# Shorter node tail and table stage in a four-layer gated graph network: gathered table without biases, destination terms made in pieces, sums cleared in rounds

## What was changed

- The gathered table holds only D and B terms, without biases. VectorE and ScalarE copy it in turns, two tiles at a time, into the free `rows` buffers. The relu of the nodes works in place, with a first chunk split in two, each relu ahead of the table copy that it stands beside.
- The destination terms (E, with the D, E and C biases) are made in the next layer's block: four tiles before its first group, then three tiles behind each of the first seven groups, in banks that the sums leave free.
- The A terms are made a tile a round on TensorE, in the same banks, instead of at once at the start. The B bias enters as bias times `den` (`lift`).
- `acc` is cleared 128 columns a round, the last layer adds `h` to `x` there on VectorE instead of on GpSimd. The node work after the last group covers 64 columns instead of 192.
- The edge statistics are aggregated last, and their scale and shift are worked out at the next layer's start. The first four groups' gathers read the indices directly.
- TensorE gets `unread` matmuls, whose result is not used, between the last sums and the table.

```diff
...
+PIECES = [(0, CH // 2), (CH // 2, CH)] + [(c * CH, min((c + 1) * CH, NP)) for c in range(1, NCH)]
+TILE_PAIRS = (NT + 1) // 2
+BUSY = 3
+PIECE_TILES = 3
+DST_PIECES = (NT - TC) // PIECE_TILES
...
+        self.stage = rows[:].rearrange("p u q f -> p (u q) f")
...
     def tensor(self, pe):
...
+        for p in range(TILE_PAIRS):
+            pe.wait_ge(self.ready, p + 1 if p < 2 else p // 2 + 2)
+            if p >= len(self.ps):
+                pe.wait_ge(self.s_by_scalar if p % 2 else self.s_by_vector, (p - len(self.ps)) // 2 + 1)
+            for i, j in enumerate(self.tiles(p)):
+                n = nodes_in(j)
+                last = pe.matmul(self.ps[p % len(self.ps)][0:n, 2 * i * P:2 * (i + 1) * P], self.k.h[:, j * P:j * P + n], self.weights,
+                                 start=True, stop=True)
+            last.then_inc(self.s_pair, 1)
...
+    def vector(self, dve, p):
+        staged, bank = self.of_pair(dve, p)
+        dve.tensor_copy(staged, bank).then_inc(self.s_by_vector, 1)
+
+    def scalar(self, act, p):
+        staged, bank = self.of_pair(act, p)
+        act.activation(staged, bank, ACT.Copy).then_inc(self.s_by_scalar, 1)
...
+class DstTerms:
...
+    def biases(self, pe):
+
+        for n, part in enumerate((0, 2, 3)):
+            last = pe.matmul(self.ps_bias[:, 0:P], self.k.ones[0:1, :], self.rows[:, part * P:(part + 1) * P], start=n == 0, stop=n == 2)
+        last.then_inc(self.s_bias_sum, 1)
+
...
+    def first_product(self, pe):
+        for j in range(TC):
+            last = pe.matmul(self.scatter.ps[0][:, j * P:(j + 1) * P], self.k.h[:, j * P:(j + 1) * P], self.weights, start=True, stop=True)
+        last.then_inc(self.s_made, 1)
...
+    def first_terms(self, dve):
+        dve.wait_ge(self.s_made, 1)
+        dve.tensor_tensor(self.stage[:, 0:TC, :], self.scatter.ps[0][:].rearrange("p (j f) -> p j f", f=P),
+                          self.bias[:].unsqueeze(1).broadcast_to([P, TC, P]), ALU.add).then_inc(self.s_first, 1)
...
+    def first_store(self, sp):
+        sp.wait_ge(self.s_first, 1)
+        sp.dma_start(self.k.dram["t_dst"][0:CH, :].rearrange("(j p) f -> p j f", p=P), self.stage[:, 0:TC, :]).then_inc(self.s_first_stored, 16)
+        sp.wait_ge(self.s_first_stored, 16)
...
+    def product(self, pe, p, two):
+
+        for i, j in enumerate(self.tiles(p)):
+            n = nodes_in(j)
+            pe.matmul(self.part(two, i, n), self.k.h[:, j * P:j * P + n], self.weights, start=True, stop=True)
...
+    def terms(self, dve, p, done):
...
+        last = dve.tensor_tensor(self.stage[:, at.start:at.start + full, :], bank[:, 2 * W:2 * W + full * P].rearrange("p (j f) -> p j f", f=P),
+                                 self.bias[:].unsqueeze(1).broadcast_to([P, full, P]), ALU.add)
...
 class NodeTiles:
...
+    def product(self, pe, two, at, n):
+
+        pe.matmul(self.own(two, n), mat(self.k, LAYER_MATS + 5 * self.layer + 3), self.k.h[:, at], start=True, stop=True)
...
+    def lift(self, dve, i, at, n):
+
+        wait(dve, self.s_fresh, i)
+        dve.scalar_tensor_tensor(out=self.part[:, 0:n], in0=self.k.acc[:, 1, at], scalar=col(self.k, B_COLS + self.layer), in1=self.k.acc[:, 0, at],
+                                 op0=ALU.mult, op1=ALU.add).then_inc(self.s_lifted, 1)
...
+    def last_product(self, pe, bank):
+
+        pe.matmul(bank[:, 0:P + REST], mat(self.k, LAYER_MATS + 5 * self.layer + 3), self.k.h[:, EARLY * P:NP], start=True, stop=True).then_inc(self.s_own, 1)
+
+    def clear(self, dve, at):
+        n = at.stop - at.start if isinstance(at, slice) else P
+        dve.tensor_scalar(self.k.acc[:, :, at], self.k.ones[:, 0:n].unsqueeze(1).broadcast_to([P, 2, n]), 0.0, None, ALU.mult)
...
+    def finish(self, dve, i, at, n, own):
...
+        dve.scalar_tensor_tensor(out=self.fresh[:, at], in0=own, scalar=col(self.k, LAYER_COLS + 5 * self.layer), in1=self.part[:, 0:n],
+                                 op0=ALU.add, op1=ALU.add).then_inc(self.s_fresh, 1)
...
+def gather_rounds(pool, k, table, rows, idx, s_idx, s_seen, s_rows, s_free):
...
+        ahead = isinstance(r, int) and r == 0
+        if not ahead:
+            pool.wait_ge(s_idx, j.g - U + 1)
+            pool.sem_inc(s_seen, 1)
+        for q in range(T):
+            source = k.src[:, u * T + q:u * T + q + 1] if ahead else idx[:, u * T + q:u * T + q + 1]
+            pool.indirect_dma_start(out=rows[:, u, q, :], out_offset=None, in_=table,
+                                    in_offset=bass.IndirectOffsetOnAxis(ap=source, axis=0)).then_inc(s_rows[u], 16)
...
         def _(pool):
-            gather_rows(pool, k, t, k.dram["t256"], rows, idx, s_idx, s_seen, s_rows, s_gated)
-            if final:
-                for c in range(NCH):
-                    pool.tensor_tensor(chunk(k.x, c), chunk(k.x, c), chunk(k.h, c), ALU.add).then_inc(s_xh, 1)
+            gather_rounds(pool, k, k.dram["t256"], rows, idx, s_idx, s_seen, s_rows, s_gated)
...
+                sp.wait_ge(s_bias, 16)
+            else:
+                load_edges(At(0, 0))
+                dst.first_store(sp)
+                for u in range(U):
+                    load_window(At(0, u))
+                    if u + 1 < U:
+                        load_edges(At(0, u + 1))
...
+                    if dst is not None and j.exists and isinstance(r, int) and j.g == DST_PIECES + 1:
+                        dst.store(sp, DST_PIECES - 1)
+                        dst.all_stored(sp)
+                    load_window(ahead)
...
+                if dst is not None and isinstance(r, int) and 2 <= j.g <= DST_PIECES:
+                    dst.store(sp, j.g - 2)
...
+            if layer:
+                act.activation(std[:, 1:2], k.edge_moments[:, 1:2], ACT.Sqrt, bias=k.ln_eps[:]).then_inc(s_edge_std, 1)
+            act.activation(loaded[:], k.ln_eps[:], ACT.Sigmoid)
+            if layer:
+                act.wait_ge(s_edge_terms, 1)
+            turned(At(0, 0))
             relu_of(At(0, 0))
-            turned(At(0, 0))
+            turned(At(0, 1))
             relu_of(At(0, 1))
-            turned(At(0, 1))
-            nodes.kept(act, early_banks)
...
-            for c in range(NCH):
-                act.activation(chunk(nodes.ah, c), chunk(nodes.fresh, c), ACT.Relu, bias=shift_node[:], scale=scale_node[:]).then_inc(s_lift, 1)
+            for i, (a, b) in enumerate(PIECES):
+                act.activation(nodes.fresh[:, a:b], nodes.fresh[:, a:b], ACT.Relu, bias=shift_node[:], scale=scale_node[:]).then_inc(s_lift, 1)
+                if not final and i >= 3:
+                    table.scalar(act, 2 * (i - 3) + 1)
             if not final:
-                act.wait_ge(s_mom, 2)
-                act.activation(std[:, 1:2], moments[:, 1, 1:2], ACT.Sqrt, bias=k.ln_eps[:]).then_inc(s_std, 1)
+                table.scalar(act, TILE_PAIRS - 2)
...
-            def sums(j):
+            def sums(j, own=None, n=P):
+
                 if not j.exists:
                     return
+                wait(pe, scatter.s_acc, j.g - 1)
+                if own is not None:
+                    nodes.product(pe, j.two, own, n)
+                if dst is not None and isinstance(j.round, int) and j.g < DST_PIECES:
+                    dst.product(pe, j.g, j.two)
                 pe.wait_ge(s_gated, j.g + 1)
-                scatter.tensor(pe, j, [[(q, values[:, j.two, q, :]) for q in range(T)] for values in (gated, sig)])
+                pe.wait_ge(scatter.s_oh, j.g + 1)
+                scatter.products(pe, scatter.ps[j.two], j.slot,
+                                 [[(q, values[:, j.two, q, :]) for q in range(T)] for values in (gated, sig)]).then_inc(scatter.s_sum, 1)
+
...
-            if not final:
-                if layer == 0:
-                    pe.wait_ge(s_bias, 16)
-                table.biases(pe)
+            if dst is not None:
+                dst.biases(pe)
+                dst.first_product(pe)
             pe.wait_ge(s_blank, 2)
-            embed(At(0, 0))
             turn(At(0, 0))
-            embed(At(0, 1))
+            if embeds:
+                embed(At(0, 0))
+                embed(At(0, 1))
             turn(At(0, 1))
-            nodes.products(pe, early_banks)
-            pe.wait_ge(nodes.s_ah, NCH)
-            if not final:
-                pe.wait_ge(table.s_bias, 1)
             edge_terms(At(0, 0))
-
-            def step(r, u):
+            if dst is not None:
+                pe.wait_ge(dst.s_first, 1)
+                pe.wait_ge(dst.s_bias, 1)
+
...
+            def step_with_nodes(r, u):
+                step(r, u, nodes.columns(r - LAG) if u == U - 1 else None)
+
+            for r in range(LAG):
+                for u in range(U):
+                    step(r, u)
+            with pe.Fori(LAG, R - 1) as r:
+                for u in range(U):
+                    step_with_nodes(r, u)
+            for u in range(U):
+                step_with_nodes(R - 1, u)
+            pe.wait_ge(s_new, G - 1)
```

(132 more changed lines are left out.)

227 lines of the change are left out of this document (140 added, 87 removed).

## The computation

```python
for l in range(4):
    h_in, e_in = (h, e)
    Ah = h @ Aw[l] + Ab[l]; Bh = h @ Bw[l] + Bb[l]
    Dh = h @ Dw[l] + Db[l]; Eh = h @ Ew[l] + Eb[l]
    Ce = e @ Cw[l] + Cb[l]
    e_new = Dh[src] + Eh[dst] + Ce
    sigma = sigmoid(e_new)
    num = segment_sum(sigma * Bh[src], dst)
    den = segment_sum(sigma, dst)
    h_new = _bn(Ah + num / (den + 1e-06), gh[l], bh[l])   # statistics over the nodes
    h = h_in + relu(h_new)
    e = e_in + relu(_bn(e_new, ge[l], be[l]))             # statistics over the edges
```

## The kernel as it stood

| what | value |
|---|---|
| time, median of 3 (lowest, highest) | 3382.67 us (3372.82, 3383.26) |
| the profiled execution, its own time | 3385.48 us |
| its span in the trace | 3382.7 us |
| TensorE, share busy | 86% |
| GpSimd, share busy | 65% |
| VectorE, share busy | 67% |
| ScalarE, share busy | 49% |
| mean granted TensorE clock | 0.942 of full |
| gathers of the gated layers | 1664, first at 1045.0 us, last at 3351.0 us |

### Its profile

The page is one execution under the profiler, slowest core; times in us unless marked ns, Lnnn a source line. Parts: engine busy times, 40 slices in busy tenths (PEclk is TensorE's granted clock), DMA queues, the critical chain, the costliest instruction groups (busy, mean ns, idle before and its releaser), DMA issues. The chain is left out here.

```text
span 3382.7 us, 76845 instructions
## 1 busy us (share of the span) xinstructions
PE 2913.8 (86%) x19027; PEld 2427.2 (72%) x19027; DVE 2265.8 (67%) x5500; ACT 1653.4 (49%) x3142; POOL 2204.8 (65%) x2173
## 2 busy tenths in 40 slices
PE   5999998799987888887899999888888887878886
PEld 3777776344455888787688888777787766877775
DVE  6988887672334565555677777767676776666666
ACT  4988887685752222223344444344343334444443
POOL 5777777132214777775577777377777746777775
PEclk9999999898997999999899999989999988898987
DMA  3444443000005776675899999788888858878784
GB/s 123 129 125 121 125 124 109 1 0 1 10 28 161 218 216 212 212 214 160 266 325 325 322 325 324 236 258 264 257 264 256 260 185 274 260 258 262 257 259 158
DMA packets 432233, 666.69 MB, mean 197 GB/s; under 512 B 70790, under 2 KB 206152, under 8 KB 431897
## 3 DMA queue, kind: packets, MB, share of 16 engines
q1 hardware_dynamic: 338970, 420.29, 37.2%
q0 software_dynamic: 93184, 245.50, 25.2%
HBM read 533.99 MB, written 131.53 MB: 197 GB/s over the span
## 5 line engine op out<-in xcount | busy, mean ns | idle before, releaser
L890 POOL DMA_INDIRECT g_in_rows<-t,g_in_idx x1664 | 1662.3, 999 | 673.1 <-issue 462.4
L2695 ACT ACTIVATE g_in_sig<-g_in_new 128x512 f32<-128x512 f32 x416 | 262.5, 631 | 1187.6 <-DVE g_in_new L2868 1172.4
L2739 PE MATMUL g_in_new<-g_in_dst_rows,g_in_onehot_t 128*128 128x256 f32 x1664 | 545.3, 411 | 92.5 <-ACT g_in_onehot_t L2682 86.4
L2868 DVE TENSOR_TENSOR g_in_new<-g_in_new,g_in_rows 128x512 f32<-128x512 f32 x416 | 286.2, 688 | 309.0 <-DMA g_in_rows<-t,g_in_idx 278.1
L1506 POOL DMA_INDIRECT e_in_rows<-t,all_src x416 | 406.8, 978 | 128.0 <-issue 127.4
L964 PE MATMUL g_in_sum<-g_in_onehot,g_in_sig 128*128 128x64 f32 x3328 | 450.1, 279 | 0.0
L964 PE MATMUL g_in_sum<-g_in_onehot,g_in_gated 128*128 128x64 f32 x3328 | 431.3, 274 | 11.2 <-DVE gated_in_acc L991 11.2
L2742 PEld LDWEIGHTS g_in_new<-all_mats,g_in_e 128*128 128x128 f32 x2496 | 402.6, 203 | 38.9
L964 PEld LDWEIGHTS g_in_sum<-g_in_onehot,g_in_gated 128*128 128x128 f32 x3328 | 418.8, 198 | 12.3 <-DVE g_in_gated L2872 11.9
L964 PEld LDWEIGHTS g_in_sum<-g_in_onehot,g_in_sig 128*128 128x128 f32 x3328 | 415.5, 196 | 0.0
L2742 PE MATMUL g_in_new<-all_mats,g_in_e 128*128 128x128 f32 x2496 | 402.5, 286 | 0.0
(11 more groups left out here) (249 smaller groups left out, 4771.2 us busy)
## 6 DMA issues: line engine op xcount, KB each, us to landing
g_in_new_in<-new SPq DMA_DIRECT2D x416, 256.0 KB
new<-g_in_new_t SPq DMA_DIRECT2D x312, 256.0 KB
g_in_e_in<-in_attr_t SPq DMA_DIRECT2D x208, 256.0 KB
g_in_e_in<-e SPq DMA_DIRECT2D x208, 256.0 KB
e_in_attr<-in_attr SPq DMA_DIRECT2D x104, 256.0 KB
g_in_rows<-t,g_in_idx POOLq DMA_INDIRECT x1664
g_in_dst_rows<-t_dst SPq DMA_DIRECT2D x832, 32.0 KB
e<-g_in_e SPq DMA_DIRECT2D x104, 256.0 KB
```

What stands on the lines that cost most here:

```text
L890: pool.indirect_dma_start(out=rows[:, u, q, :], out_offset=None, in_=table, in_offset=bass.IndirectOffsetOnAxis(ap=idx[:, u * T + q:u * T ...
L2695: act.activation(sig[:, j.two], new[:, j.two], ACT.Sigmoid).then_inc(s_sig, 1)
L2739: pe.matmul(ps_new[j.two][:, 2 * n * P:2 * (n + 1) * P], onehot_t[:, j.two, n * P:(n + 1) * P], dst_rows[:, j.slot, :], start=True, stop=F ...
L2868: dve.tensor_tensor(new[:, j.two], edge_terms, rows[:, u, :, 0:P], ALU.add).then_inc(s_new, 1)
```

## Expected

Gathers or TensorE were taken to bound each layer inside, a serial chain the stretches between. Turns 33.3, layer 3 4.4, layer 1 -2.2, end 5.8 and first start 0.7 sum to 42 us less: 3341 us, range 3324 to 3362.

## On the chip

New time over old: 0.9929, so faster.

The changed kernel takes 3354.11 us (median of 4, 3352.51 to 3355.77) against 3380.49 us before (median of 4, one execution more than in the table ahead): 26.4 us less, a ratio of 0.9929 with a 95% interval of 0.9909 to 0.9948. That is 5.8 us more than the medians differ: by their own times the two profiled executions differ by 29.7 us, 3.3 more than the medians, and the other 2.5 lie outside the spans.

What follows compares the result with a forecast made beforehand.

Steps and rivals of the forecast that it cites:

- the turns: Between layers, three times: a shorter serial chain before the next first gather, 11.1 us less a turn, 33.3 us for three.
- the table stage: In each turn, first relu to last staged tile: at TensorE's rate, 256 columns a pair instead of 384, 8 us less.
- The part behind the last copy: In each turn, last staged tile to gather (5.96 us): about 1.3 us go, as a small store and the index copy leave.
- the node tail: In each turn, node work after the last group: 64 instead of 192 columns, about 1.8 us less.
- layer 1: Layer bound by TensorE: 41 products among the groups cost 8.8 us, the shorter start gives 6.6 us, entered as minus 2.2 us.
- the shorter start gives it 6.6 us: At layer 1's start: 6.6 us gained, set against the 8.8 us of added products.
- layer 3: Before the fifth group's gathers: a wait of 4.42 us goes, since A products and clearing leave the start.
- the end: After the last layer's gathers: about 4 us without GpSimd's adds and 1.8 us for the shorter tail, 5.8 us in the sum.
- The largest rival named: Every round of all layers: VectorE's added lift and clearing delay it 0.7 us, 62 us, giving 3403 us; thought unlikely.

## Afterwards

### Why the prediction was right in direction, and 16 us too high in gain

The forecast was 3341 us, 42 us below the time known then; 3354.11 was measured, 26.4 us below a before of 3380.49. A turn, below, is the stretch between two layers in which no gather runs; layers are counted from 0.

**The main cause, and it was right: the turns.** The forecast was that the change acts between layers, where a serial chain keeps the gathers waiting, and that the table stage goes at TensorE's rate, 256 columns a tile instead of 384, which takes it from 20.3 to 12.3 us. It took 20.3, 21.8 and 21.8 us in the three turns and takes 12.8, 12.8 and 13.6, 24.7 us less together. With 128 unread columns put back on each tile, the three stages were 16.1 us longer and the kernel took 3370.15 us, 16.0 us above the changed kernel. By the ratios to the kernel before in each series it is 13.5 us. So TensorE's columns alone make 13 to 16 of the 26 us. A further part is the clock, which the forecast left out: before, TensorE came to the table after 7.1 us of idle time and the granted clock was 0.50 over its first 2 us; with the unread products ahead it is 1.00. Without those products, and nothing else altered, the three stages were 5.0 us longer and the three turns as a whole 3.1 us. Some 4 of the 24.7 us were not taken apart. The part behind the last copy was said to shrink by 1.3 us a turn and shrank by 1.1, 1.5 and 0.6.

**Mis-sized: the node tail.** Working off 64 instead of 192 columns was put at 1.8 us a turn. From the last gather's end to the first relu it took 15.6, 18.8 and 14.9 us before and takes 12.8, 20.1 and 15.7: 0.7 us for all three together. In the other six traces of changed kernels the three took 46.0 to 48.6 us, where they took 49.3 before, so 0.7 to 3.3 us stand against the 5.4 forecast. In the changed kernel's trace other waits in this stretch grew: in layer 1 the last group is added 8.2 us after the last gather instead of 7.4, and in layer 2 the last sums end 8.7 us after its last add instead of 6.7. Why was not tried.

**Mis-sized, the largest miss: layer 1.** It was said that TensorE binds this layer, that 41 products of 0.215 us cost it 8.8 us, and that a shorter start gives 6.6 back, 2.2 us in all. It was 12.6 us. The products were sized nearly right: there are 44 (23 for the A terms, 21 for the destination terms); a round costs 0.22 us more, and 0.22 again with the products doubled; the destination pieces cost 0.25 us a product, so 5.2 us for them and 5.0 for the A terms, some 10 us. The rival, that VectorE's new work in each round delays each group, is out: with its two instructions issued twice layer 1 took 539.7 us. What failed is the step "the shorter start gives it 6.6 us", for which the forecast gave no working. The A products and the clearing did leave the start, but a round trip took their place: the first destination terms are stored, waited for and read back before the first group, and behind them stood the loads of the second, for which TensorE waited 8.05 us. From first gather to VectorE's first add the start went from 19.7 to 17.9 us, 1.8 less; in four other runs with the same order of loads it took 18.3 to 19.1. A second such wait, for the last pieces, cost 1.8 us of idle time and, with the clock at its lower level for some 6 us behind it, about 3 us more of longer products. The 3 us are this execution's: in three of those four runs the wait came to 1.2 to 1.7 us and the clock stayed up.

Issuing two groups' loads first and moving the second wait brought TensorE's first edge term from 15.4 to 10.9 us, but layer 1 took 539.0 us, only 2.4 less than the changed kernel's and 0.7 less than two runs with the old order, since waits for loads came up a few groups later. So the loads behind the round trip are what TensorE waits for at the start, and it is not shown that the layer would be shorter with them in time. Up to group 24 the DMA engines are busy for a share of 0.94 in that run, 0.92 in the changed one and 0.93 before, with 44.8 MB moved where it was 42.8 before; that these bytes, and not the order, are the limit is argued from that and not shown. How much of the lost start another order could return stays open.

**Right: layer 3 and the end.** The wait of 4.42 us before the fifth group's gathers is gone, waits of 1.15 and 3.74 us before later ones are new, and the layer is 3.1 us shorter, where 4.4 was forecast. It took 550.9 us; five other traces without doubled products have 548.1 to 554.1, against 554.0 before, so the size is uncertain. With the `h` adds off GpSimd, VectorE's add of the last group came 2.9 us after the last gather instead of 7.5, and the end is 5.3 us shorter, where 5.8 was forecast. That is read from the two traces; no run put the adds back.

**Not forecast: layer 0.** It was 5.8 us shorter in the profiled executions. GpSimd never waits between groups 40 and 103 in either kernel; 44 of the 252 gather issues of groups 40 to 102 took over 1.1 us before and 32 after, and 20 to 31 in the other six runs of changed kernels. All seven have the layer at 533.5 to 536.5 us, the kernel before in its one trace at 541.7. Whether the change does that or chance was not tried.

**The sum.** Against the forecast the turns gave 28.5 instead of 33.3 us and layer 1 took 12.6 instead of 2.2; layer 0 gave 5.8 us and layer 2 gave 1.2 that were not forecast, and layer 3 and the end gave 1.8 less than forecast. That leads from 42 to the 32.2 us between the two traces. The medians differ by only 26.4, so about 6 us of the miss lie in no stretch that the traces show, and without layer 0 the forecast would have been farther off. The largest rival named, 62 us for VectorE's new work in each round, did not come true: with that work issued twice the kernel took 3350.0 us in its one execution.

### What to carry to other kernels

Work moved out of a serial stage into a loop is free only where the loop has another bound; in the one layer of four that TensorE bound, each product came back at its full price, round by round. When a start is shortened, look at what the new first item waits for: a store that is read back puts its whole round trip there, and every load issued behind it is late by as much. An earlier start may only move the wait: check the end of the stage, not its beginning. And take a loss of a few us seen in one trace to a second trace of the same stretch before building on it: the 5 us lost at groups 8 to 12 here were 2 to 4 in other runs.

### What the runs showed of the hardware

A wait of 1.78 us in the middle of steady work was followed by TensorE's lower clock level: the instructions behind it took 2.08 us instead of 1.08 for some 6 us, so the wait cost more in slow products (about 3 us) than in idle time. The length of the wait alone does not decide it. With 1.26 and 0.48 us of waiting at the same groups, in the run with 384 columns in the table, the clock stayed at 1.00; with 1.09 and 0.48 us, in the run without unread products, products of 0.6 us took 1.06 behind it. Ahead of the table a wait of 1.42 us left the unread products behind it at 3.18 us, and one of 1.88 us, in the run with VectorE's new work issued twice, stretched them to 4.73.

In the changed kernel, with unread products ahead of it, the granted clock was 1.00 over the first 2 us of each table stage. Without them, after 7 us of idle time, the first four tiles took 3.46 us and the next four 1.89. The Trainium skill, page "TensorE: Matmul & The Clock Gate", section on the HAM clock gate, says that "the default state is throttled, and activity releases the throttle". By that sentence the trace agrees.

How long SyncE waits for a store varied with what was issued before it: the same 256 KB of destination terms kept it 3.4 to 4.6 us with one group's loads before them, 4.1 us with two groups' and 9.1 us with four groups'. One trace each stands behind the last two.
